# State-space layer of a language-model tower: the product with C moves from VectorE to ScalarE, between two transposes on TensorE

## What was changed

A unit's states are no longer multiplied by C on VectorE. TensorE transposes them in blocks of 128x128 (positions now on partitions) into one of two PSUM buffers `stage`, four blocks at a time; ScalarE copies each quarter to SBUF with C as its scale per partition; TensorE transposes the blocks back and sums them in PSUM. C is laid out with positions on partitions by a small product per scale (`ct`). The skip term x*D becomes a product with a diagonal matrix that opens the sum in PSUM, so that one VectorE pass does the gate. All preparation moves from `work` to the two `stage` buffers, in pieces of 512 columns, and `plan` is arranged anew; the residual add of the fusion step moves into TensorE's sum; and ScalarE loads the table with Exp and Ln by hand once after each burst of Silu.

```diff
@@ buffers
-        pick = sb("pick", [P, 2 * ST, P], BF16)
+        skip = sb("skip", [P, SCALES, DT2, P])
+        pick = sb("pick", [P, ST, P], BF16)
+        yg = sb("yg", [P, DT2 * SEQ])
+        ct = [sb(f"ct{s}", [P, LEN[s] // P, ST]) for s in range(SCALES)]
+        QUART = 4
+        weighed = sb("weighed", [P, QUART, HALF])
-        cps = ps("c", [P, UW])
+        stage = [ps(f"stage{k}", [P, HALF]) for k in range(2)]
@@ plan
-            if prev:
-                at[2].append(("out", 2))
-                at[5].append(("fuse",))
-            for u, use in zip((1, 3, 4, 6, 7), prep(1)):
-                at[u].append(use)
-            for u, use in zip((8, 9, 11, 12), prep(2)):
-                at[u].append(use)
+            if prev:
+                at[1] += items("out", 2)
+                at[4] += items("fuse")
+            at[2] += items("xi", 1) + items("xi", 2) + items("z", 1) + items("z", 2)
+            at[6] += items("xp", 1)
+            at[8] += items("ct", 1) + items("dt", 1)
+            at[10] += items("xp", 2)
+            at[11] += items("ct", 2) + items("dt", 2)
+            at[12] += items("z")
             if nxt:
-                for u, use in zip((13, 14, 15, 16, 17, 18, 19, 21, 22, 24), FIRST):
-                    at[u].append(use)
-            at[18].append(("out", 0))
-            at[26].append(("out", 1))
+                at[13] += items("turn")
+                at[14] += items("xi")
+                at[15] += items("xp")
+                at[16] += items("ct")
+                at[17] += items("dt", 0, (0, 1))
+                at[21] += items("dt", 0, (2, 3))
+            at[18] += items("out")
+            at[26] += items("out", 1)
@@ ScalarE
+            def weigh(n, bank, u, i):
+                s, v = scale_of(u)
+                act.wait_ge(s_ready, n + 1)
+                for h, at, q, t in blocks(s, v, i):
+                    cut = slice(h * DI, (h + 1) * DI)
+                    ins = nc.scalar.activation(weighed[:, i, cut], stage[bank][:, cut], ACT.Copy,
+                                               scale=ct[s][:, t // P, q:q + 1])
+                ins.then_inc(s_taken, 1)
...
+                    for i in range(QUART if full else 0):
+                        if i == 2:
+                            if u + 1 < NU:
+                                decays(b, u + 1, not prev and u == 0)
+                            elif nxt:
+                                decays(b + 1, 0, False)
+                        weigh(n, bank, pu, i)
+                        n, bank = n + 1, 1 - bank
...
+                        consume(n, bank, use, row_of(use, b), (1 - k) if later else k, fresh)
+                        if silu_ends(at[u], x):
+                            nc.scalar.preload_act_table_set("natural_log_exp_and_others")
@@ VectorE
-                for d in tiles:
-                    ins = nc.vector.scalar_tensor_tensor(out=dtx[s][:, d, :], in0=xc[s][k][:, d, :], scalar=cols[:, 2, s, d:d + 1],
-                                                         in1=yps[:, d, 0:LEN[s]], op0=ALU.mult, op1=ALU.add)
...
-                nc.vector.tensor_tensor(flat(dtx[s], tiles), flat(dtx[s], tiles), flat(sz[s][k], tiles),
-                                        ALU.mult).then_inc(s_post, 1)
+                nc.vector.tensor_tensor(out, yps[:, :, 0:LEN[s]], sz[s][:], ALU.mult).then_inc(s_post, 1)
...
-                    if prev or u >= 2:
-                        dve.wait_ge(s_y, i - 1)
+                    if u == 0 and prev:
+                        dve.wait_ge(s_ready, base)
+                    elif prev or u >= 2:
+                        dve.wait_ge(s_ready, base + (slot_at(at, u - 1, prev) + QUART))
...
-                    dve.wait_ge(s_c, i + 1)
-                    dve.wait_ge(s_scan, i + 1)
-                    nc.vector.tensor_tensor(hb[:, r], hb[:, r], cps[:].unsqueeze(1).to_broadcast([P, DT2, UW]),
-                                            ALU.mult).then_inc(s_g, 1)
@@ TensorE
+            def turn(n, bank, u, i):
+                s, v = scale_of(u)
+                pe.wait_ge(s_taken, n - 1)
+                for h, at, q, t in blocks(s, v, i):
+                    for d in range(DT2):
+                        to = h * DI + d * P
+                        ins = nc.tensor.transpose(stage[bank][:, to:to + P], hb[:, u % 2, d, at:at + P], g.ident[:])
+                ins.then_inc(s_ready, 1)
+
+            def back(n, b, u, i, k, reused):
+                s, v = scale_of(u)
+                if v == 0 and i == 0:
+                    if reused:
+                        pe.wait_ge(s_post, b * 3 + s)
+                    for d in range(DT2):
+                        for c, wd in banks(LEN[s]):
+                            nc.tensor.matmul(yps[:, d, c:c + wd], skip[:, s, d, :], xc[s][k][:, d, c:c + wd], start=True,
+                                             stop=False)
+                pe.wait_ge(s_taken, n + 1)
+                for h, at, q, t in blocks(s, v, i):
+                    for d in range(DT2):
+                        ins = nc.tensor.matmul(yps[:, d, t:t + P], weighed[:, i, h * DI + d * P:h * DI + (d + 1) * P],
+                                               g.ident[:], start=False,
+                                               stop=(q == ST - 1 and (t + P) % min(HALF, LEN[s]) == 0),
+                                               is_transpose=True)
+                if i == QUART - 1:
+                    ins.then_inc(s_y, 1)
...
+                    if full:
+                        pe.wait_ge(s_scan, b * NU + u)
+                        turn(n, bank, pu, 0)
+                        turn(n + 1, 1 - bank, pu, 1)
+                    if u + 1 < NU:
+                        pe.wait_ge(s_u, b * NU + (u + 1))
+                        spread(b, u + 1)
+                    elif nxt:
+                        pe.wait_ge(s_u, b * NU + (u + 1))
+                        spread(b + 1, 0)
+                    lag = []
+                    if full:
+                        turn(n + 2, bank, pu, 2)
+                        back(n, pb, pu, 0, pk, reused)
+                        turn(n + 3, 1 - bank, pu, 3)
+                        back(n + 1, pb, pu, 1, pk, reused)
+                        lag = [(n + 2, pb, pu, 2, pk, reused), (n + 3, pb, pu, 3, pk, reused)]
+                        n = n + QUART
+                    for x, use in enumerate(at[u]):
+                        produce(n, bank, use, row_of(use, b), (1 - k) if use[:2] in NEXT_ROW or use[:2] in PREV_ROW else k,
+                                False)
+                        n, bank = n + 1, 1 - bank
+                        if lag:
+                            back(*lag.pop(0))
+                    for one in lag:
+                        back(*one)
```

More of the change, by code:

```diff
@@ L1420, in mamba_phase @@
         NU = sum(UNITS)
+        PIECES = [DT2 * t // HALF for t in LEN]
         conv_w = sb("conv_w", [P, SCALES, TAPS, DI])
@@ L1501, in mamba_phase, with items @@
         block = ctx.enter_context(nc.Block())
[L1503 to L1507, removed]
+        FOLDS = SCALES + SCALES * DT2 + 2
+        def items(kind, s=0, js=None):
+            if js is None:
+                js = range({"turn": 2, "fuse": 2, "ct": 1, "xp": -(-LEN[s] // HALF),
+                            "out": -(-LEN[s] // HALF)}.get(kind, PIECES[s]))
+            return [(kind, s, j) for j in js]
+        START = (items("turn") + items("xi") + items("xp") + items("ct") + items("dt"))
         def plan(prev, nxt):
@@ L1538, in batches, with blocks, unit_before @@
         def batches(main, eng):
-            main(0, 0, len(FIRST), plan(False, True), False, True)
+            odd = len(START) + N_FIRST
+            main(0, 0, len(START), len(START) % 2, FIRST, False, True)
             with eng.Fori(0, (BATCH - 2) // 2) as i:
[L1542 to L1552, removed]
+                main(i * 2 + 1, 1, use_base(i * 2 + 1), odd % 2, FULL, True, True)
+                main(i * 2 + 2, 0, use_base(i * 2 + 2), (odd + N_FULL) % 2, FULL, True, True)
+            main(LAST, LAST % 2, use_base(LAST), (odd + N_FULL * (LAST - 1)) % 2, FINAL, True, False)
         def piece(s, j):
             at = j * HALF
[L1557 to L1563, removed]
+            wd = min(HALF, LEN[s])
+            return [(c, (at + c) // LEN[s], (at + c) % LEN[s], wd) for c in range(0, HALF, wd)]
+        def blocks(s, v, i):
+            out = []
+            for h in range(2):
+                at = (2 * i + h) * P
+                out.append((h, at, v * NS[s] + at // LEN[s], at % LEN[s]))
+            return out
+        def unit_before(b, u):
+            return (b, u - 1) if u else (b - 1, NU - 1)
         split_no = lambda b, s: b * 3 + (s + 1)
@@ L1633, in softplus @@
             def softplus(b, s, p, kr, first):
-                tiles = PARTS[s][p]
-                n = len(tiles) * LEN[s]
+                n = SEQ if s == 0 else DT2 * LEN[s]
```

(149 more changed lines are left out.)

326 lines of the change are left out of this document (120 added, 206 removed).

## The program it belongs to

```python
def _mamba(x, in_w, conv_w, conv_b, xp_w, dt_w, dt_b, A_log, D_skip, out_w):
    xi, z = jnp.split(x @ in_w.T, 2, axis=-1)
    ...
    xc = jax.nn.silu(xc)                        # after a causal convolution of 4 taps
    dt, Bm, Cm = jnp.split(xc @ xp_w.T, [dtr, dtr + D_STATE], axis=-1)
    dt = jax.nn.softplus(dt @ dt_w.T + dt_b)
    A = -jnp.exp(A_log)
    def step(h, inp):
        dt_t, B_t, C_t, x_t = inp
        h = h * jnp.exp(dt_t[:, :, None] * A) + (dt_t * x_t)[:, :, None] * B_t[:, None, :]
        return (h, jnp.einsum('bds,bs->bd', h, C_t))
    _, ys = jax.lax.scan(step, h0, ...)
    y = ys.transpose(1, 0, 2) + xc * D_skip
    return y * jax.nn.silu(z) @ out_w.T
```

## Where the time went without the edit

| | |
|---|---|
| median of 3 runs | 11,603.24 us (11,601.45 to 11,609.74) |
| profiled execution, its own time | 11,604.7 us |
| its span in the trace | 11,602.9 us |
| granted TensorE clock, mean share of full speed | 0.861 |
| busy over the span | TensorE 76%, VectorE 60%, ScalarE 38%, GpSimd 40% |
| Mamba stage: first TensorE transposition (line 1963) to the last (line 2001) | 4530.2 to 9506.5 us |

### One profiled run, no edit

How to read it: one execution, slowest core, us unless ns; L and a number is a source line. 1 busy time by engine, 2 the same in 40 slices (tenths; PEclk the granted TensorE clock), 3 DMA queues, 4 the chain that set the end, 5 groups by cost and what they waited for, 6 DMA issues and landing times. The chain is left out here.

```text
span 11602.9 us, 109722 instructions
## 1 busy us (share of the span) xinstructions
PE 8842.1 (76%) x35105; PEld 4559.2 (39%) x35105; DVE 7011.9 (60%) x8170; ACT 4374.9 (38%) x5655; POOL 4613.6 (40%) x2514
## 2 busy tenths in 40 slices
PE   5578888888999931766676766666766759999999
PEld 4422222222376620333333333333333326666666
DVE  2266666666322122999999999999999972222222
ACT  1124444444411201444444444444444423333333
POOL 7601100111143045577676777777777730000000
PEclk6579999999866965888888888888888879999999
DMA  2221122222000221000000000000000000000000
GB/s 87 59 34 31 24 34 31 34 34 34 10 18 15 68 70 57 0 4 4 4 4 4 4 4 4 4 4 4 4 1 4 4 21 8 9 7 9 7 9 8
DMA packets 211102, 225.40 MB, mean 19 GB/s; under 512 B 29193, under 2 KB 163505, under 8 KB 210248
## 3 DMA queue, kind: packets, MB, share of 16 engines
q1 hardware_dynamic: 182008, 169.50, 6.9%
q0 software_dynamic: 28672, 50.72, 1.5%
HBM read 139.32 MB, written 88.87 MB: 20 GB/s over the span
## 5 line engine op out<-in xcount | busy, mean ns | idle before, releaser
L1914 DVE TENSOR_TENSOR_SCAN m_hb<-m_da,m_hb 128x2048 f32<-128x2048 f32 x448 | 2137.8, 4772 | 52.2 <-DVE m_hb L1906 3.4
L2021 PE MATMUL m_y<-m_hb,g_ident 128*128 128x512 f32 (+1 forms) x4096 | 2020.2, 634 | 37.4 <-DVE m_dtx L1857 33.3
L656 DVE TENSOR_REDUCE a_tops<-a_work 128x1 f32<-128x512 f32 x2048 | 1279.6, 684 | 435.5 <-PE a_work L743 420.4
L593 ACT ACTIVATE a_pt<-a_score 128x1024 f32<-128x1024 f32 x1024 | 1036.6, 1023 | 1330.7 <-PE a_score L770 1327.8
L1810 ACT ACTIVATE m_da<-m_dt,m_decay 128x1023 f32<-128x1023 f32 (+2 forms) x1536 | 1096.3, 781 | 910.3 <-DVE m_hb L1914 574.6
L2021 PEld LDWEIGHTS m_y<-m_hb,g_ident 128*128 128x128 f32 x4096 | 912.7, 227 | 834.4 <-issue 682.2
L2248 DVE SCALAR_TENSOR_TENSOR t_h<-t_down,t_comb,t_h 128x128 f32<-128x128 f32 x1024 | 288.4, 345 | 1573.1 <-PE t_down L2304 1573.1
L1906 DVE TENSOR_TENSOR m_hb<-m_work,m_dtx 128x2048 f32<-128x2048 f32 x448 | 1023.3, 2284 | 307.6 <-PE m_work L2009 168.2
L1919 DVE TENSOR_TENSOR m_hb<-m_hb,m_c 128x2048 f32<-128x2048 f32 x448 | 1025.1, 2288 | 46.7
L2009 PE MATMUL m_c<-m_bc,m_pick 128*128 128x512 bf16 (+1 forms) x1024 | 328.7, 422 | 936.3 <-DVE m_hb L1919 936.2
L2294 PE MATMUL t_up<-t_xt,t_up_w 128*128 128x512 f32 x2048 | 971.8, 619 | 69.4 <-ACT t_hid L2179 69.4
(11 more groups left out here) (283 smaller groups left out, 12461.9 us busy)
## 6 DMA issues: line engine op xcount, KB each, us to landing
part_rows<-a_parts SPq DMA_DIRECT2D x32, 768.0 KB, 3.7
a_qs<-part_rows SPq DMA_DIRECT2D x96, 256.0 KB, 8.8
a_ks<-part_rows SPq DMA_DIRECT2D x96, 256.0 KB, 8.9
slots_x<-e_zeros SPq DMA_DIRECT2D x20, 512.0 KB, 4.8
x_rows<-slots_x SPq DMA_DIRECT2D x16, 640.0 KB
slots_y<-x_outs SPq DMA_DIRECT2D x16, 640.0 KB, 4.5
first_layer_out<-g_h SPq DMA_DIRECT2D x16, 512.0 KB, 3.3
m_hl<-first_layer_out SPq DMA_DIRECT2D x16, 512.0 KB, 4.0
```

The costliest lines, as they stand in the source:

```text
L593: nc.scalar.activation(pt[:, s % RING, :], score[s % 2][:], ACT.Exp, scale=HD ** -0.5).then_inc(s_exp, 1)
L656: ins = nc.vector.tensor_reduce(tops[:, c, col:col + 1], work[:, cols], AX_X, ALU.max)
L1914: nc.vector.tensor_tensor_scan(every, da[:, r].rearrange("p d c -> p (d c)"), every, 0.0, ALU.mult, ALU.add).then_inc(s_scan, 1)
L2021: ins = nc.tensor.matmul(yps[:, d, c:c + wd], g.ident[:], hb[:, u % 2, d, at:at + wd], start=(v == 0 and m == 0), stop=(v == UNITS[s] - 1 ...
```

## A guess before measuring

VectorE was taken to bound the state-space stage, busy 279 of 300 us. Its third pass saves 1025 us, less 15 to 25 us per row, partly covered by skip and fusion passes: net about 1000, so 10,600 us, 8 in 10 between 10,350 and 11,000.

## Timing with the edit

The kernel now needs 1.5% more time.

The changed kernel takes 11,777.5 us (median, 11,769.96 to 11,792.74) where the kernel before takes 11,605.4 us: a ratio of 1.015, 95% interval 1.0132 to 1.0167. It is slower by 172 us, or 1.5%. The span of the profiled execution is 11,774.4 us.

A forecast was written before the change was run, and what follows sets the result against it.

The forecast's parts named there:

- VectorE's third pass over a unit's states: State-space stage: the change removes this VectorE pass, 2288 ns a unit, 448 times, saving 1025 us.
- 6 to 7.5 us a unit: State-space stage: each engine is left with about this much work a unit, none with much slack.
- 32 transposes a unit: TensorE: 128x128 transposes, about 4.6 us a unit, roughly what it drops in float32 sums and row spreads.
- eight scaled copies: ScalarE: copies of 128x256 at 381 ns each, about 3.05 us a unit, while most table switches go.
- the term for what is given back: Preparation in each row: 15 to 25 us of roughly 64 lost beyond present waits, partly covered by skip and fusion passes.
- bunched convolution pieces between the transposes: TensorE: up to four pieces behind one unit, between the transposes; part of the 15 to 25 us a row.
- softplus passes that stand too near to each other: GpSimd: two passes only four shorter units apart, ScalarE waiting for the first; part of the 15 to 25 us.
- the skip pass and the add of the fusion step: VectorE: both leave it, a smaller gain not counted apart, covering part of what is given back.
- The strongest rival: TensorE and ScalarE: transposes at 202 ns alternate over two banks, 11.5 us a unit, about 11,800 us; slower had chance 0.05.

## Review

### Why the prediction was wrong

The forecast was 10,600 us, between 10,350 and 11,000; measured were 11,777.5 us, 172 us or 1.5% more than before. A time within 2% of the kernel before, as this one is, had been given a chance of 0.02.

**The unit itself was forecast rightly.** The forecast took away VectorE's third pass over a unit's states (2288 ns, 448 times), and that pass went as said. It left each engine with 6 to 7.5 us a unit. Where nothing else is being prepared, the time from one unit's scan to the next fell from 9.14 to 6.64 us, VectorE's two passes back to back; over the whole stage TensorE was busy 7.8 us a unit and ScalarE 6.9. The estimates beside it were fair: 32 transposes a unit took (1209.5 + 1201.3)/448 = 5.4 us where 4.6 were put, and eight scaled copies 1416.9/448 = 3.2 us where 3.05 were put. Over 28 undisturbed units the gain is 70 us a row, against 64 in the forecast.

**The step that failed is the term for what is given back.** Each row of the batch was to lose 15 to 25 us of this gain again, beyond the waits that were there already. Measured as the time of a row above 28 undisturbed units, the loss rose from 50 to 133 us, by 83 us, more than the 70 gained; VectorE's waits alone rose from about 14 to about 108 us a row. The forecast named both places, bunched convolution pieces between the transposes and softplus passes that stand too near to each other, but put them at 15 to 25 us together without working that out from a row of the trace. The sum was loose besides: 1025 us saved less 16 rows of 15 to 25 us is 625 to 785 us, and the skip pass and the add of the fusion step, which were to cover part of what is given back, saved VectorE only 109 us in all (75.8 + 80.8 + 19.5 us at lines 1857, 1861 and 1866 before, 67.3 us at line 1904 after). So the forecast's own terms make 735 to 895 us, not the 1000 it used.

**What it overlooked is who stands behind whom.** Before, a stop of ScalarE or TensorE cost VectorE little: it waited about 210 us between 4700 and 9400 us. Within a unit ScalarE made only the decays, one unit ahead, and a half of `hb` (the buffer of the states) came free by TensorE's sums alone. After the change a half of `hb` comes free only when sixteen blocks have gone through two PSUM buffers that ScalarE empties in order, and the preparation uses the same two buffers. So a stop of ScalarE can stop TensorE, and TensorE VectorE. In one such case ScalarE stood 19.5 us before a softplus piece, because its scratch buffers were free only when GpSimd had finished the softplus pass before; TensorE stood 17.8 us behind it and VectorE 13.7 us behind TensorE. VectorE's waits in the same stretch rose to about 1,590 us.

**The main cause of the slowdown is this coupling: stops of ScalarE and TensorE for the preparation now reach VectorE.** Those for GpSimd's softplus are the largest part that was isolated. With that chain cut from eleven operations to two, the changed kernel took 11,125 us, 652 us less, and the time from scan to scan at units 12 and 22 of a row fell from 25.7 and 24.4 us to 10.6 and 11.7. The same cut gave the kernel before only 360 us (11,245 us). In both, 84 to 89 us of this came from the scans themselves, which grew shorter. So with the short chain the change is faster by 120 us, and with the whole chain it is slower by 172: the chain costs the new order 292 us more than the old one, and that turns the sign. Second are the bunched convolution pieces: with the convolution cut to one tap of its four the changed kernel took 11,503 us, 275 us less, but the kernel before was not run with that cut. With both cuts the changed kernel took 10,887 us (these three times of the changed kernel are single executions), still above the forecast although work was left out: a row then stood 80 us above its 28 undisturbed units, 53 less than the 133. Some 60 us of VectorE's waits a row remain in that run, spread over the units that carry other preparation. At the unit that takes longest there (20.8 us), VectorE's gate stood 11.2 us in one row for sums whose last blocks came behind pieces that make and lay out B and C for the next row; so the trace shows preparation in the way there too, but no run took these pieces away, and what each of them costs stays open.

**A better order alone did not bring the gain.** With all work kept and softplus and convolution dealt out over more units, the time was 11,637 us, 140 us less than the changed kernel and 0.22% above the kernel before: the waits at units 12 and 22 went away, but VectorE now waited for GpSimd itself at the next row's start, 293 us in 15 rows where it had been 57, because the last softplus pass ended too late. GpSimd is busy 68% of the stage (3305 of 4860 us), some 217 us of a row's 319, and in the kernel before it was 3381 of 4860 us, some 213 of a row's 305. The forecast has no term for this: 1000 us less leaves a row of about 243 us, of which GpSimd would be busy nine tenths if its operations kept their durations (an estimate from these numbers). Whether a shorter row still holds it with another order, no run here shows.

**The strongest rival had the right time for a wrong reason.** It gave about 11,800 us, by transposes at 202 ns and a unit of 11.5 us throughout. A unit does take 319/28 = 11.4 us on average, but the trace shows 1209.5/7168 = 169 ns a transposition and 6.64 us a unit when undisturbed; the loss sits in some units of each row. Another suspect was the place of VectorE's gate, the pass that multiplies the finished sums by silu(z): done one unit later, the kernel took 11,748 us, some 30 us less, and most of the waiting only moved by a unit.

The Trainium skill, Perfetto Trace Analysis, section Optimization Strategy, advises to look for the gaps on the engine that one optimises and to find the semaphore, and the instruction, that each waits for. The trace agrees that this is the question here: from 6000 to 6300 us of the changed kernel no engine was busy for more than 203 of 300 us.

### What to carry to other kernels

When work moves from the bound engine to two engines with slack, count not only their busy time but also what they stand still for: a wait that was hidden comes through as soon as the bound engine's buffers come free through them (here 13.7 us of one stop of 19.5). Before pricing such a change, list every wait of the receiving engines (ScalarE's waits for GpSimd were 430 us in the trace before, lines 1775 and 1810) and ask which of them the new chain passes on. Long preparation that runs in order on the engines of such a ring, or through its buffers, is best placed where its wait is shorter than the ring can cover, or given buffers of its own; dealing it out over more units was worth 140 us here, and buffers of its own were not tried.

### What the runs showed of the hardware that was not expected

**GpSimd and the scan hold each other up.** Timelines of the changed kernel, first GpSimd in a softplus pass and then VectorE:

```profile
6101.01 2.35 POOL L1664 TENSOR_TENSOR m_t_one<-m_t_one,m_t_exp 128x1024 f32<-128x1024 f32 x1 [0.18 <-POOL m_t_one L1663]
6103.54 6.25 POOL L1665 TENSOR_TENSOR m_t_ln<-m_t_ln,m_t_one 128x1024 f32<-128x1024 f32 x1 [0.18 <-POOL m_t_one L1664]
...
6113.76 6.26 POOL L1668 TENSOR_TENSOR m_t_ln<-m_t_ln,m_t_one 128x1024 f32<-128x1024 f32 x1 [0.18 <-POOL m_t_one L1667]
```

```profile
6101.64 6.01 DVE L1944 TENSOR_TENSOR_SCAN m_hb<-m_da,m_hb 128x2048 f32<-128x2048 f32 x1
...
6113.15 4.71 DVE L1944 TENSOR_TENSOR_SCAN m_hb<-m_da,m_hb 128x2048 f32<-128x2048 f32 x1
```

The scan that starts at 6101.64, while a GpSimd operation runs, takes 6.01 us where an undisturbed one takes 4.42; in the whole trace the 116 scans that start over half a microsecond before such an operation ends take 5.20 us on average, the others 4.48. A GpSimd operation that starts within a scan takes 6.25 us instead of 2.35 and ends about 2.1 us after the scan (6109.79 after 6107.65, 6120.02 after 6117.86), so nearly the whole of its work seems to lie behind it; all 169 two-input operations of this shape that start within a scan end 2.13 to 2.19 us after it. So eleven operations that take 1.05 to 3.65 us each where no scan disturbs them come to a softplus pass of 40 us (5974.4 to 6014.5 us in this trace). The Trainium skill, GPSIMD Engine Reference, section 1. Specifications, says that GpSimd shares its SBUF interfaces with VectorE, with contention where a VectorE instruction has two SBUF inputs; the scan reads two tensors of SBUF, and this trace agrees.

**A stop also costs TensorE its clock.** Busy time of TensorE and its granted clock (PEclk) in the changed kernel, around the stop of 17.8 us that ends at 6016.24 us:

```profile
core 0: us, PE busy (x), PEclk, DMA share, GB/s
6000.00:6016.00 16.00, 0.00 (x0) 0.50 0.00 0
6016.00:6020.00 4.00, 3.67 (x14) 0.50 0.01 2
6020.00:6024.00 4.00, 3.35 (x18) 0.97 0.00 0
```

After 17.8 us without work, TensorE goes on at the lower level (1.2 GHz) in the stretch from 6016 to 6020 us, where four transposes take 1.06 to 1.12 us; in the next stretch it is at the upper one (2.4 GHz) for the most part, and the groups of four that start at 6020.57 and 6022.79 us take 0.60. The Trainium skill, TensorE: Matmul & The Clock Gate, section What's actually happening, says that the share of clock pulses let through follows how busy the engine has been; the trace agrees. Over the stage it is a small thing: the granted clock from 4620 to 9480 us is 0.84 after and 0.87 before.
